# A planner that orders a four-layer graph network: urgency classes replaced by the longest chain behind each step

## The chip, the cores and the metric

One core of one Trainium2 chip runs the whole program. The metric is the device time of one execution, in microseconds (us); lower is better.

## The reference, cut to what matters

`x` is 4096 x 128, `adj` is 4096 x 4096, all float32. Four layers follow each other, each with a residual:

```python
h = relu(layernorm(x));  x = x + L0(h, adj)   # relu(D^-1/2 (adj+I) D^-1/2 (h W) + b), D = row sums of adj+I
h = relu(layernorm(x));  x = x + L1(h, adj)   # hyperbolic: norms, artanh, tanh per row, adj @ tangent, relu of it
h = relu(layernorm(x));  x = x + L2(h, adj)   # D^-1/2 (adj+I) D^-1/2 h W^T + b
h = relu(layernorm(x));  x = x + L3(h, adj)   # relu(adj @ (h W))
```

The heavy part is four products of the same 4096 x 4096 matrix with a 4096 x 128 one. A layer's input in any row block needs only that row block of the layer before it, but its product needs all row blocks.

## The kernel before, in words

**Tiles.** The matrix is cut into 8 x 8 tiles of 512 x 512, a row block being called a slab. `TILE_ORDER` lists 202 visits to tiles; a visit (i, c, jobs) loads tile (i, c) (1 MB) into one of 7 slots of `raw` and serves one or two jobs: a job is a product of the tile with slab c of one layer's input, added up for slab i in one of four accumulators in PSUM. Many visits serve two layers at once, for example (0 "end", 1 "part"). In layer 0, 28 further loads (`piece`) bring the tiles above the diagonal by rows for the row sums.

**Units.** Each visit is two units of 1024 columns, numbered u = 0 to 403. float32 precision is kept by splitting: ScalarE rounds the unit (`hi`, line 622), VectorE subtracts (`lo`, line 772), and TensorE does three products for each 512 columns, hi by s_hi, lo by s_hi, hi by s_lo (lines 1092 to 1095), so six matmuls for a unit of one job and twelve for one of two jobs. `hi` and `lo` have four buffers each (SPLIT = 4), so `hi` of unit u waits for unit u - 4 on TensorE.

**The steps between layers.** When all of a slab's tiles are in: `sum` (VectorE, accumulator to SBUF, lines 1030 and 1032), `turn` (TensorE, by the weights, line 1115, or a transposition in layer 1), `x` (VectorE, lines 796 to 816), `stats` (VectorE, line 776), `ln` (GpSimd, a power, lines 1187 and 1189), `h` (ScalarE, line 645), then `s_hi` (ScalarE) and `s_lo` (VectorE, line 1019), which the next layer's units wait for. Between layers 0 and 1 there is more: `turn_h` (line 1149), `hT`, `times_w` (line 1162), `m`, and, for the groups of slabs 4 to 7, 2 to 3 and 0 to 1, a chain called the hyperbolic one: `hyp2` (VectorE), `logs` (ScalarE, line 721), `hyp3`, `htanh` (line 725), `hyp4`, `hyp4pow` (GpSimd, line 1220), `logs_sum` (line 728), `hyp5` (line 926), and for each slab `mul` (ScalarE, line 735), `bias` (VectorE, line 1053), `s_hi` (line 677), `s_lo`. Layer 1 ends with `relu`, `postpow`, `post`, `tanh` ahead of its `x`. Slabs finish layers 0 and 2 in the order 7 to 0, and layers 1 and 3 in the order 0 to 7. In layer 3 `x` is followed by `send`, the store of the slab.

**The planner.** `plan()` (line 235) runs in Python when the kernel is built and writes out one order of steps for each engine. It declares each step with its engine, the steps that it waits for and a cost in us from the table `US` (line 221), then plays the steps forward: of all engines it takes the one that can start earliest, and on it one of the steps that are ready at that moment. An engine never idles in this play while a step of its is ready, and no step is interrupted. The same play gives out the 7 slots and the loads: the loads keep their fixed order `LOADS`, a slot comes free when the second `lo` of its tile, or its piece, is done. On the chip each engine runs its list strictly in order, with waits on semaphores.

**Which of the ready steps.** Each step has an urgency. `hi`, `lo`, `unit` and `piece` have (1, place of their tile in the order of loads); every other step has 0. The lowest urgency goes first, then the one that was ready first:

```python
urgency_of = lambda name: (0, 0) if total[name][1] == 0 else total[name][1]
name = min((n for n in names if waiting[n][1] <= at), key=lambda n: (urgency_of(n), waiting[n][1]))
```

So any ready step between layers goes ahead of any ready `hi`, `lo` or unit.

Of the kernel before, what the change touches and what calls it, by code (L numbers as in the profile page):

```python
# [7 lines left out]
ACT = mybir.ActivationFunctionType  # L8
# [10 lines left out]
LAST = SLABS - 1  # L19
SLOTS = 7  # L20
SPLIT = 4
BANKS = 4
STAGED = 6
# [151 lines left out]
LOADS = load_order()  # L175

RUNS = {}
# [33 lines left out]
def has_part(layer, i):  # L211
    return (layer, i, "part") in RUNS
# [22 lines left out]
def plan():  # L235
# [11 lines left out]
    def step(engine, urgency, name, *after, us=None):  # L247

        kind = (engine, name[0])
        if name[0] in IN_LINE:  # L250
            after = (*after, *([previous[kind]] if kind in previous else []))
            previous[kind] = name
        total[name] = (engine, urgency, US[name[0]] if us is None else us, after)
        left = {a for a in after if a not in ended}
        waiting[name] = [left, max([0.0] + [ended[a] for a in after if a in ended])]
        for a in left:
            follows.setdefault(a, []).append(name)
        if not left:
            open_steps[engine].append(name)
# [3 lines left out]
    def end(name, at, engine=None):  # L263
        ended[name] = at
        for other in follows.pop(name, []):
            left, ready = waiting[other]
            left.discard(name)
            if total[other][0] != engine:
                waiting[other][1] = max(ready, at + HANDOVER)
            if not left:  # L270
                open_steps[total[other][0]].append(other)

    for i in range(SLABS):
        step("DVE", 0, ("stats0", i), "consts")
        step("POOL", 0, ("ln0", i), ("stats0", i))
        step("ACT", 0, ("h0", i), ("ln0", i), *([("s_lo", 0, i - 2)] if i >= 2 else []))
        for k in range(len(PIECES[i])):
            runs = PIECES[i][k]
            load = ("piece", i, k)
            if (i, k) in BY_VECTOR:  # L280
                step("DVE", (1, LOADS.index(load)), load, ("landed", load), us=sum(0.15 + (b - a) / 965 for _, _, a, b in runs))
            else:
                step("ACT", (1, LOADS.index(load)), load, ("landed", load), us=sum(0.2 + (b - a) / 1130 for _, _, a, b in runs))
        own = ("tile", tile_at(i, i, 0))
        step("DVE", 0, ("rows", i), ("landed", own), *([("deg", i - 1)] if i else []))
        step("DVE", 0, ("row_sum", i), ("rows", i), *[("piece", i, k) for k in range(len(PIECES[i]))],
             *([("unit", 2 * tile_at(i, c, 0) + 1) for c in range(i)]))
        step("PE", 0, ("deg", i), ("row_sum", i), *([("deg1", i - 1)] if i else []))
        step("DVE", 0, ("deg1", i), ("deg", i))
        step("POOL", 0, ("dpow", i), ("deg1", i))  # L290
        step("ACT", 0, ("s_hi", 0, i), ("dpow", i), ("h0", i), us=1.3)
        step("DVE", 0, ("s_lo", 0, i), ("s_hi", 0, i), us=1.2)
    for g, (i, c, jobs, sums) in enumerate(TILE_ORDER):
        load = ("tile", g)
        at = (1, LOADS.index(load))
        eye = i == c and jobs[0][0] in (0, 2)
        if eye:
            step("POOL", 0, ("eye", g), ("rows", i) if jobs[0][0] == 0 else ("landed", load))
        for u in (2 * g, 2 * g + 1):
            step("ACT", at, ("hi", u), ("landed", load), *([("eye", g)] if eye else []), *([("unit", u - SPLIT)] if u >= SPLIT else []),  # L300
                 *([("hi", u - 1)] if u else []))
            step("DVE", at, ("lo", u), ("hi", u), *([("lo", u - 1)] if u else []))
# [9 lines left out]
            step("PE", at, ("unit", u), *after, us=JOB * len(jobs) + SUMS * sums)  # L312
    for layer in range(LAYERS):
        for n, i in enumerate(FINISH[layer]):
# [4 lines left out]
            if has_part(layer, i):  # L319
                step("ACT", 0, ("part", layer, i), ("unit", 2 * RUNS[layer, i, "part"][-1] + 1),  # L320
                     *([("sum", layer - 1, i)] if layer else []))
            step("DVE", 0, ("sum", layer, i), last, *([("part", layer, i)] if has_part(layer, i) else []),
                 *([("turn", *two_back)] if two_back else []))
            step("PE", 0, ("turn", layer, i), ("sum", layer, i), *([("x", *before_n)] if n and layer == 0 else []),
                 *([("x", *two_back)] if two_back and layer else []), us=0.8 if layer == 1 else 1.2)
            if layer == 1:
                step("ACT", 0, ("relu", 1, i), ("turn", 1, i))
                step("POOL", 0, ("postpow", 1, i), ("relu", 1, i))
                step("DVE", 0, ("post", 1, i), ("postpow", 1, i))
                step("ACT", 0, ("tanh", 1, i), ("post", 1, i))  # L330
            step("DVE", 0, ("x", layer, i), ("tanh" if layer == 1 else "turn", layer, i), us=0.7 if layer == 3 else 1.9)
            if layer == 3:
                step("ACT", 0, ("send", 3, i), ("x", 3, i))
                continue
            step("DVE", 0, ("stats", layer, i), ("x", layer, i))
            step("POOL", 0, ("ln", layer, i), ("stats", layer, i))
# [6 lines left out]
            step("ACT", 0, ("h", layer, i), ("ln", layer, i), *two_before, us=2.9 if layer == 0 else 1.7)  # L343
            if layer == 0:
                step("PE", 0, ("turn_h", 0, i), ("h", 0, i), *([("hT", *before_n)] if n else [("deg1", LAST)]))
                step("ACT", 0, ("hT", 0, i), ("turn_h", 0, i), *([("times_w", *before_n)] if n else []))
                step("PE", 0, ("times_w", 0, i), ("hT", 0, i), *([("dot", *before_n)] if n else [("row_sum", LAST)]))
                step("ACT", 0, ("m", 0, i), ("times_w", 0, i), *([("s_lo", 1, FINISH[0][n - STAGED])] if n >= STAGED else []))
                step("DVE", 0, ("dot", 0, i), ("m", 0, i))
            else:  # L350
                step("ACT", 0, ("s_hi", layer + 1, i), ("h", layer, i), ("unit", uses(layer - 1, i) - 1))
                step("DVE", 0, ("s_lo", layer + 1, i), ("s_hi", layer + 1, i))
    for q, (s0, width) in enumerate(GROUPS):
        slabs = range(s0 + width - 1, s0 - 1, -1)
        own = [("dot", 0, s) for s in slabs]
        step("DVE", 0, ("hyp1", q), *[("h", 0, s) for s in slabs], *([("hyp5", q - 1)] if q else []))
        step("POOL", 0, ("hyp1pow", q), ("hyp1", q))
        step("DVE", 0, ("hypm", q), *[("m", 0, s) for s in slabs], ("hyp1", q))
        step("POOL", 0, ("hypmpow", q), ("hypm", q), ("hyp1pow", q))
        step("DVE", 0, ("hyp2", q), ("hyp1pow", q), ("hypm", q))  # L360
        step("ACT", 0, ("logs", q), ("hyp2", q))
        step("DVE", 0, ("hyp3", q), ("logs", q), ("hypmpow", q), ("hyp2", q))
        step("ACT", 0, ("htanh", q), ("hyp3", q))
        step("DVE", 0, ("hyp4", q), ("htanh", q), *own)
        step("POOL", 0, ("hyp4pow", q), ("hyp4", q))
        step("ACT", 0, ("logs_sum", q), ("hyp4pow", q))
        step("DVE", 0, ("hyp5", q), ("logs_sum", q))
        for s in slabs:
            step("ACT", 0, ("mul", s), ("hyp5", q))
            step("DVE", 0, ("bias", s), ("mul", s))  # L370
            step("ACT", 0, ("s_hi", 1, s), ("bias", s))
            step("DVE", 0, ("s_lo", 1, s), ("s_hi", 1, s))
# [14 lines left out]
    def put_away(n, at):  # L387
        b = slot[n]
        held[b], emptied[b] = None, at + HANDOVER
        emptied_of[b] = n  # L390
    end("consts", 10.0)
    urgency_of = lambda name: (0, 0) if total[name][1] == 0 else total[name][1]
    while True:
        load_more()
        best = None
        for e, names in open_steps.items():
# [3 lines left out]
            name = min((n for n in names if waiting[n][1] <= at), key=lambda n: (urgency_of(n), waiting[n][1]))  # L400
# [7 lines left out]
        free[e] = at + total[name][2]  # L408
# [851 lines left out]
```

## Time and profile before

| | |
|---|---|
| median of 3 runs | 938.36 us (936.8 to 938.96) |
| the profiled execution's own time | 937.99 us |
| its span, first to last instruction | 936.2 us |
| TensorE busy | 826.5 us (88%) |
| VectorE busy | 692.5 us (74%) |
| ScalarE busy | 619.6 us (66%) |
| GpSimd busy | 162.1 us (17%) |
| mean granted TensorE clock | 0.968 of full |

The profiled execution's time is 1.8 us over its span; that much lies around the first and last instruction. PE is TensorE, DVE is VectorE, ACT is ScalarE, POOL is GpSimd. In a row of the trace in order of time, the number in brackets is how long the engine sat idle just before, with what released it.

### The profile page before, as it was taken

To read this page: it belongs to the slowest core of one execution; us is meant where nothing else is said; L and a number is where in the kernel's file an instruction comes from. 1 tells how busy PE (TensorE), PEld (TensorE's weight loads), DVE (VectorE), ACT (ScalarE), POOL (GpSimd) and SP (SyncE) were. 2 spreads that over 40 slices of the span, in tenths; PEclk is the share of its full clock that TensorE was granted. 3 is DMA by queue.
4 is the path that set the end of the run, shared out by engine and by line. 5 is a ranking of instruction groups with operands and counts; after the bars stand their busy time and mean duration, and the time that the engine had idled before them with its cause. 6 is when DMAs were issued, how large, how long until landed. Compare 5 with 4: busy or idle time off the path is not lost.

```text
span 936.2 us, 10864 instructions
## 1 busy us (share of the span) xinstructions
PE 826.5 (88%) x3680; PEld 675.4 (72%) x3680; DVE 692.5 (74%) x1263; ACT 619.6 (66%) x1033; POOL 162.1 (17%) x176
## 2 busy tenths in 40 slices
PE   0399999989874999898799999979699999999998
PEld 0277788877653887676578888858488888788886
DVE  5775867779887866888886566579955655699996
ACT  4778976647996755878766645477644544577774
POOL 3212212111232100203221111043300200000000
PEclk9989999999995999989999999999899999999999
DMA  9999998767471465677676555569356555599990
GB/s 376 421 422 422 420 403 307 265 227 273 175 280 69 156 235 194 270 279 266 264 270 225 181 224 207 198 226 381 125 212 224 192 208 193 203 379 379 387 373 23
DMA packets 34760, 246.54 MB, mean 263 GB/s; under 512 B 3856, under 2 KB 3984, under 8 KB 5136
## 3 DMA queue, kind: packets, MB, share of 16 engines
q1 hardware_dynamic: 33552, 243.74, 68.5%
q10 hardware_dynamic: 1152, 2.10, 0.6%
q8 instruction: 29, 0.48, 0.2%
q14 instruction: 27, 0.22, 0.1%
HBM read 243.73 MB, written 2.10 MB: 263 GB/s over the span
## 4 chain that ended last, share of the span: by engine, by line
PE 67%; DVE 16%; ACT 7%; issue 4%; POOL 3%; DMA 3%; SPq 0%; ACTq 0%; POOLq 0%; DVEq 0%
PE acc L1092 20%; PE acc L1095 20%; PE acc L1094 20%; DVE lo L772 7%; PE m_ps L1074 4%; ACT hi L622 2%; DVE stats L776 2%; DMA raw<-adj_tiles 2%; ACT h L645 1%; PE o_ps L1074 1%; DVE relu_o L796 1%; ACT staged L735 1%; POOL raw L1208 1%; DMA bias<-biases 1%; ACT raw L629 1%
## 5 line engine op out<-in xcount | busy, mean ns | idle before, releaser
L772 DVE TENSOR_TENSOR lo<-raw,hi 128x1024 fp32r<-128x1024 f32 x404 | 486.9, 1230 | 168.8 <-ACT hi L622 162.2
L622 ACT CAST hi<-raw 128x1024 fp32r<-128x1024 f32 x404 | 416.8, 1050 | 237.3 <-PE acc L1095 231.8
L1092 PE MATMUL acc<-hi,s_hi 128*128 128x512 f32 x1024 | 413.2, 404 | 49.7 <-DVE lo L772 34.5
L1094 PE MATMUL acc<-lo,s_hi 128*128 128x512 f32 x1024 | 405.2, 396 | 0.0
L1095 PE MATMUL acc<-hi,s_lo 128*128 128x512 f32 x1024 | 405.1, 396 | 0.0
L1092 PEld LDWEIGHTS acc<-hi,s_hi 128*128 128x128 f32 x1024 | 196.6, 192 | 101.0 <-DVE lo L772 45.8
L1095 PEld LDWEIGHTS acc<-hi,s_lo 128*128 128x128 f32 x1024 | 196.0, 191 | 42.4
L1094 PEld LDWEIGHTS acc<-lo,s_hi 128*128 128x128 f32 x1024 | 196.9, 192 | 39.9
L1208 POOL TENSOR_TENSOR raw<-raw,ident 128x128 f32<-128x128 f32 x64 | 50.3, 815 | 175.4 <-DMA raw<-adj_tiles 98.6
L645 ACT ACTIVATE h<-x,ln_bias,ln_scale 128x128 f32<-128x128 f32 x128 | 52.7, 483 | 38.7 <-POOL ln_bias L1189 37.1
L1187 POOL TENSOR_TENSOR ln_scale<-var_eps,minus_half 128x4 f32<-128x4 f32 x24 | 34.5, 1437 | 188.6 <-DVE minus_mean L786 188.6
L629 ACT ACTIVATE raw<-raw 128x2048 f32<-128x2048 f32 (+3 forms) x35 | 46.1, 1319 | 3.3 <-DMA raw<-adj_rows 3.3
L1074 PE MATMUL m_ps<-hi,mean_r 128*128 128x512 f32 x84 | 34.2, 407 | 2.3 <-DVE lo L772 2.3
L1074 PE MATMUL m_ps<-lo,mean_r 128*128 128x512 f32 x84 | 33.9, 404 | 0.0
L1135 PE MATMUL h_ps<-ones,hT 128*128 128x1 f32 x64 | 8.5, 254 | 27.0 <-DVE hT L988 27.0
L1135 PEld LDWEIGHTS h_ps<-ones,hT 128*128 128x128 f32 x64 | 9.1, 208 | 27.6 <-issue 27.0
L776 DVE BATCH_NORM_STATS2 stats<-x 128x6 f32<-128x128 f32 x128 | 27.9, 281 | 0.9
L1115 PE MATMUL o_ps<-w,o_sb 128*128 128x128 f32 x128 | 18.3, 289 | 9.6 <-DVE o_sb L1030 8.9
L1115 PEld LDWEIGHTS o_ps<-w,o_sb 128*128 128x128 f32 x128 | 17.3, 200 | 11.8 <-DVE o_sb L1030 9.8
L1019 DVE TENSOR_TENSOR s_lo<-h,s_hi 128x512 fp32r<-128x512 f32 x16 | 11.0, 690 | 18.2 <-ACT s_hi L681 18.2
L1213 POOL TENSOR_TENSOR scale_d<-deg,minus_half 128x4 f32<-128x4 f32 x8 | 11.8, 1471 | 73.3 <-DVE deg L1005 61.4
L1183 POOL TENSOR_TENSOR rstd<-var_eps,minus_half 128x4 f32<-128x4 f32 x8 | 15.3, 1912 | 48.9 <-DVE minus_mean L786 48.9
(130 smaller groups left out, 511.3 us busy)
## 6 DMA issues: line engine op xcount, KB each, us to landing
raw<-adj_tiles SPq DMA_DIRECT2D x202, 1024.0 KB, 4.9
raw<-adj_rows SPq DMA_DIRECT2D x28, 1024.0 KB, 10.6
x<-x_rows SPq DMA_DIRECT2D x1, 2048.0 KB, 7.6
out_rows<-x ACTq DMA_DIRECT2D x8, 256.0 KB, 4.4
w<-weights SPq DMA_DIRECT2D x1, 256.0 KB, 7.7
bias<-biases SPq DMA_DIRECT2D x1, 192.0 KB, 8.1
```

Of the source, the lines that this page charges most:

```text
L622: nc.scalar.copy(hi[:, u % SPLIT, :], raw[:, SLOT[n], hh * UNIT:(hh + 1) * UNIT]).then_inc(hi_ready, 1)
L629: last = nc.scalar.activation(run, run, ACT.Copy, accum_out=above[:, i, e, s:s + 1])
L645: last = nc.scalar.activation(h[p % 2][:, k:k + 1, :], rows(x, i, k), ACT.Relu, bias=ln_bias[:, p % SLABS, k:k + 1], scale=ln_scale[:, p % ...
L772: nc.vector.tensor_tensor(lo[:, u % SPLIT, :], src, hi[:, u % SPLIT, :].bitcast(FP32), ALU.subtract).then_inc(lo_ready, 1)
L776: last = nc.vector.bn_stats(stats[:, k, :], rows(x, i, k))
L1074: last = nc.tensor.matmul(row_ps[i % SUM_BANKS], mean_r[:], part_of[:, t * SLAB:(t + 1) * SLAB], start=g == SUMMED[i][0] and hh == 0 and t ...
L1092: nc.tensor.matmul(acc[bank][:], s_hi[layer % 2][:, j, :], a, start=run not in started, stop=False)
L1094: nc.tensor.matmul(acc[bank][:], s_hi[layer % 2][:, j, :], b, start=False, stop=False)
L1095: last = nc.tensor.matmul(acc[bank][:], s_lo[layer % 2][:, j, :], a, start=False, stop=ends)
L1115: last = nc.tensor.matmul(to[:, k, :], src[:, k * P:(k + 1) * P], w[:, layer, :], start=k == 0, stop=k == TILES - 1)
L1187: nc.gpsimd.tensor_tensor(ln_scale[:, at, :], var_eps[:, at, :], minus_half[:], ALU.pow).then_inc(scale_ready, 1)
L1208: last = nc.gpsimd.tensor_tensor(spot, spot, ident[:], ALU.add)
```

## The change

The urgency goes out of every declaration. After all steps are declared, and before they are played forward, the steps are put in an order in which each stands behind those that it waits for, and gone through from the last to the first: `rest[name]` is the step's own planned cost plus the largest `rest` among the steps that wait for it (plus 0.06 us where that one is on another engine). Of the ready steps an engine takes the one with the largest `rest`, then the one that was ready first. Tiles, their order, the order of loads, costs, dependencies and every instruction stay; the edges include those from unit to unit, from slab to slab of one kind of step, and those of accumulators and buffers, but not the slots of `raw`.

```diff
-    def step(engine, urgency, name, *after, us=None):
+    def step(engine, name, *after, us=None):
...
-        total[name] = (engine, urgency, US[name[0]] if us is None else us, after)
+        total[name] = (engine, US[name[0]] if us is None else us, after)
...
-        step("DVE", 0, ("stats0", i), "consts")
+        step("DVE", ("stats0", i), "consts")
...
-            step("ACT", at, ("hi", u), ("landed", load), *([("eye", g)] if eye else []), *([("unit", u - SPLIT)] if u >= SPLIT else []),
+            step("ACT", ("hi", u), ("landed", load), *([("eye", g)] if eye else []), *([("unit", u - SPLIT)] if u >= SPLIT else []),
...
+    line, rest, left = [], {}, {n: len(v[0]) for n, v in waiting.items()}
+    ready = ["consts"] + [("landed", n) for n in LOADS]
+    while ready:
+        name = ready.pop()
+        line.append(name)
+        for other in follows.get(name, []):
+            left[other] -= 1
+            if not left[other]:
+                ready.append(other)
+    for name in reversed(line):
+        longest = max([rest[other] + (HANDOVER if total[other][0] != total.get(name, [None])[0] else 0.0) for other in follows.get(name, [])] + [0.0])
+        rest[name] = longest + (total[name][1] if name in total else 0.0)
     end("consts", 10.0)
-    urgency_of = lambda name: (0, 0) if total[name][1] == 0 else total[name][1]
...
-            name = min((n for n in names if waiting[n][1] <= at), key=lambda n: (urgency_of(n), waiting[n][1]))
+            name = min((n for n in names if waiting[n][1] <= at), key=lambda n: (-rest[n], waiting[n][1]))
```

## Rows read from the trace of the kernel before

**Rows 1.** The page: busy time, share of the span and instructions of each engine.
```profile
PE 826.5 (88%) x3680; PEld 675.4 (72%) x3680; DVE 692.5 (74%) x1263; ACT 619.6 (66%) x1033; POOL 162.1 (17%) x176
```

**Rows 2.** Busy time by stretch: stretch, length, engines, clock, DMA share, GB/s.
```profile
222.00:298.00 76.00, 52.04 (x261) 42.42 (x260) 65.90 (x197) 63.22 (x174) 20.04 (x16) 0.86 0.55 206
...
298.00:365.00 67.00, 66.63 (x303) 55.17 (x302) 45.53 (x107) 41.23 (x77) 6.82 (x5) 0.98 0.49 173
...
365.00:411.00 46.00, 38.32 (x161) 29.76 (x160) 40.07 (x102) 37.27 (x68) 7.07 (x5) 0.93 0.65 251
411.00:478.00 67.00, 55.68 (x229) 42.82 (x228) 56.64 (x109) 52.30 (x109) 16.10 (x15) 0.95 0.74 273
...
478.00:606.00 128.00, 128.00 (x572) 106.03 (x571) 81.25 (x147) 71.68 (x145) 19.31 (x24) 1.00 0.58 212
...
645.00:679.00 34.00, 24.96 (x107) 19.58 (x106) 33.18 (x81) 21.13 (x32) 13.27 (x15) 0.90 0.56 201
```

**Rows 3.** TensorE's waits over the whole span: us in total, times, longest.
```profile
PE acc L1092 <- DVE lo L772: 34.5, 27, 3.4
...
PE h_ps L1149 <- ACT h L645: 11.3, 1, 11.3
PE o_ps L1115 <- DVE o_sb L1030: 8.9, 2, 5.5
```

**Rows 4.** The hyperbolic chain of slabs 4 to 7, in order of time: VectorE.
```profile
268.50 0.17 DVE L872 TENSOR_SCALAR hyp<-nrm 128x16 f32<-128x16 f32 x1
...
274.07 0.17 DVE L888 TENSOR_TENSOR hyp<-hyp,nrm 128x16 f32<-128x16 f32 x1
...
288.40 0.24 DVE L926 RECIPROCAL hyp<-hyp 128x16 f32<-128x16 f32 x1
...
291.23 4.56 DVE L1053 SCALAR_TENSOR_TENSOR staged<-hyp_b,hyp,staged 128x128 f32<-128x128 f32 x16 [1.42 <-ACT staged L735]
...
298.08 2.50 DVE L1019 TENSOR_TENSOR s_lo<-staged,s_hi 128x512 fp32r<-128x512 f32 x4 [0.41 <-ACT s_hi L677]
```

**Rows 5.** The same chain: ScalarE.
```profile
271.31 1.28 ACT L721 ACT_TABLE_LOAD   x1
...
276.26 1.28 ACT L725 ACT_TABLE_LOAD   x1
...
297.38 2.16 ACT L677 CAST s_hi<-staged 128x512 fp32r<-128x512 f32 x4
```

**Rows 6.** The same chain: GpSimd.
```profile
280.99 2.90 POOL L1220 TENSOR_TENSOR hyp<-hyp,half 128x16 f32<-128x16 f32 x1 [9.43 <-DVE hyp L917]
```

**Rows 7.** `x` and `stats` of slab 0 of layer 1 in one go on VectorE.
```profile
429.59 1.14 DVE L813 SCALAR_TENSOR_TENSOR x<-relu_o,hyp,x 128x128 f32<-128x128 f32 x4
430.76 0.87 DVE L776 BATCH_NORM_STATS2 stats<-x 128x6 f32<-128x128 f32 x4
```

**Rows 8.** TensorE in order of time, behind them.
```profile
433.50 0.80 PE L1092 MATMUL acc<-hi,s_hi 128*128 128x512 f32 x1 [2.41 <-DVE lo L772]
```

**Rows 9.** Two stretches of 5 us behind an idle of 3.2 us: matmuls and granted clock.
```profile
397.00:402.00 5.00, 4.99 (x12) 3.92 (x13) 4.83 (x12) 1.05 (x1) 0.00 (x0) 0.50 0.72 287
402.00:407.00 5.00, 4.77 (x20) 3.53 (x18) 2.89 (x9) 4.41 (x11) 0.00 (x0) 0.93 0.91 342
```

**Rows 10.** The power of `ln` on GpSimd, at two places.
```profile
288.57 1.01 POOL L1187 TENSOR_TENSOR ln_scale<-var_eps,minus_half 128x4 f32<-128x4 f32 x1 [4.68 <-DVE minus_mean L786]
...
372.60 1.91 POOL L1187 TENSOR_TENSOR ln_scale<-var_eps,minus_half 128x4 f32<-128x4 f32 x1 [35.56 <-DVE minus_mean L786]
```

**Rows 11.** VectorE, the group of all `lo`: busy, mean ns, idle before.
```profile
L772 DVE TENSOR_TENSOR lo<-raw,hi 128x1024 fp32r<-128x1024 f32 x404 | 486.9, 1230 | 168.8 <-ACT hi L622 162.2
```

**Rows 12.** The end of the program: the last `turn` and the last `x`.
```profile
931.88 1.16 PE L1115 MATMUL h_ps<-w,o_sb 128*128 128x128 f32 x8 [0.79 <-DVE o_sb L1032]
...
933.07 0.69 DVE L816 SCALAR_TENSOR_TENSOR x<-h_ps,x 128x512 f32<-128x512 f32 x1 [1.25 <-PE h_ps L1115]
```

**Rows 13.** TensorE alone, 96 to 198.5 us: busy, clock, DMA share, GB/s.
```profile
96.00:198.50 102.50, 102.01 (x460) 1.00 0.89 343
```

More of the change, by code:

```diff
@@ L252, in step @@
             previous[kind] = name
-        total[name] = (engine, urgency, US[name[0]] if us is None else us, after)
-        left = {a for a in after if a not in ended}
-        waiting[name] = [left, max([0.0] + [ended[a] for a in after if a in ended])]
-        for a in left:
+        total[name] = (engine, US[name[0]] if us is None else us, after)
+        waiting[name] = [set(after), 0.0]
+        for a in after:
             follows.setdefault(a, []).append(name)
-        if not left:
-            open_steps[engine].append(name)
     follows = {}
@@ L280, in plan @@
             if (i, k) in BY_VECTOR:
-                step("DVE", (1, LOADS.index(load)), load, ("landed", load), us=sum(0.15 + (b - a) / 965 for _, _, a, b in runs))
+                step("DVE", load, ("landed", load), us=sum(0.15 + (b - a) / 965 for _, _, a, b in runs))
             else:
-                step("ACT", (1, LOADS.index(load)), load, ("landed", load), us=sum(0.2 + (b - a) / 1130 for _, _, a, b in runs))
+                step("ACT", load, ("landed", load), us=sum(0.2 + (b - a) / 1130 for _, _, a, b in runs))
@@ L284, in plan @@
         own = ("tile", tile_at(i, i, 0))
-        step("DVE", 0, ("rows", i), ("landed", own), *([("deg", i - 1)] if i else []))
-        step("DVE", 0, ("row_sum", i), ("rows", i), *[("piece", i, k) for k in range(len(PIECES[i]))],
+        step("DVE", ("rows", i), ("landed", own), *([("deg", i - 1)] if i else []))
+        step("DVE", ("row_sum", i), ("rows", i), *[("piece", i, k) for k in range(len(PIECES[i]))],
              *([("unit", 2 * tile_at(i, c, 0) + 1) for c in range(i)]))
-        step("PE", 0, ("deg", i), ("row_sum", i), *([("deg1", i - 1)] if i else []))
@@ L289, in plan @@
[L289 to L292, printed above, removed]
+        step("PE", ("deg", i), ("row_sum", i), *([("deg1", i - 1)] if i else []))
+        step("DVE", ("deg1", i), ("deg", i))
+        step("POOL", ("dpow", i), ("deg1", i))
+        step("ACT", ("s_hi", 0, i), ("dpow", i), ("h0", i), us=1.3)
+        step("DVE", ("s_lo", 0, i), ("s_hi", 0, i), us=1.2)
@@ L293, in plan @@
     for g, (i, c, jobs, sums) in enumerate(TILE_ORDER):
         load = ("tile", g)
-        at = (1, LOADS.index(load))
         eye = i == c and jobs[0][0] in (0, 2)
         if eye:
-            step("POOL", 0, ("eye", g), ("rows", i) if jobs[0][0] == 0 else ("landed", load))
+            step("POOL", ("eye", g), ("rows", i) if jobs[0][0] == 0 else ("landed", load))
         for u in (2 * g, 2 * g + 1):
-            step("ACT", at, ("hi", u), ("landed", load), *([("eye", g)] if eye else []), *([("unit", u - SPLIT)] if u >= SPLIT else []),
+            step("ACT", ("hi", u), ("landed", load), *([("eye", g)] if eye else []), *([("unit", u - SPLIT)] if u >= SPLIT else []),
@@ L311, in plan @@
                 after.append(("row_sum", i - SUM_BANKS))
-            step("PE", at, ("unit", u), *after, us=JOB * len(jobs) + SUMS * sums)
+            step("PE", ("unit", u), *after, us=JOB * len(jobs) + SUMS * sums)
     for layer in range(LAYERS):
@@ L319, in plan @@
             if has_part(layer, i):
[L320 removed]
+                step("ACT", ("part", layer, i), ("unit", 2 * RUNS[layer, i, "part"][-1] + 1),
                      *([("sum", layer - 1, i)] if layer else []))
[L322 removed]
+            step("DVE", ("sum", layer, i), last, *([("part", layer, i)] if has_part(layer, i) else []),
                  *([("turn", *two_back)] if two_back else []))
[L324 removed]
+            step("PE", ("turn", layer, i), ("sum", layer, i), *([("x", *before_n)] if n and layer == 0 else []),
                  *([("x", *two_back)] if two_back and layer else []), us=0.8 if layer == 1 else 1.2)
             if layer == 1:
[L327 to L331, printed above, removed]
+                step("ACT", ("relu", 1, i), ("turn", 1, i))
+                step("POOL", ("postpow", 1, i), ("relu", 1, i))
+                step("DVE", ("post", 1, i), ("postpow", 1, i))
+                step("ACT", ("tanh", 1, i), ("post", 1, i))
+            step("DVE", ("x", layer, i), ("tanh" if layer == 1 else "turn", layer, i), us=0.7 if layer == 3 else 1.9)
             if layer == 3:
[L333 removed]
+                step("ACT", ("send", 3, i), ("x", 3, i))
                 continue
[L335 to L336 removed]
+            step("DVE", ("stats", layer, i), ("x", layer, i))
+            step("POOL", ("ln", layer, i), ("stats", layer, i))
             p = SLABS + post_no(layer, i) - 2
@@ L342, in plan @@
                 two_before = [("s_lo", p // SLABS, FINISH[p // SLABS - 1][p % SLABS])]
-            step("ACT", 0, ("h", layer, i), ("ln", layer, i), *two_before, us=2.9 if layer == 0 else 1.7)
+            step("ACT", ("h", layer, i), ("ln", layer, i), *two_before, us=2.9 if layer == 0 else 1.7)
             if layer == 0:
[L345 to L349, printed above, removed]
-            else:
-                step("ACT", 0, ("s_hi", layer + 1, i), ("h", layer, i), ("unit", uses(layer - 1, i) - 1))
-                step("DVE", 0, ("s_lo", layer + 1, i), ("s_hi", layer + 1, i))
+                step("PE", ("turn_h", 0, i), ("h", 0, i), *([("hT", *before_n)] if n else [("deg1", LAST)]))
+                step("ACT", ("hT", 0, i), ("turn_h", 0, i), *([("times_w", *before_n)] if n else []))
+                step("PE", ("times_w", 0, i), ("hT", 0, i), *([("dot", *before_n)] if n else [("row_sum", LAST)]))
+                step("ACT", ("m", 0, i), ("times_w", 0, i), *([("s_lo", 1, FINISH[0][n - STAGED])] if n >= STAGED else []))
+                step("DVE", ("dot", 0, i), ("m", 0, i))
+            else:
+                step("ACT", ("s_hi", layer + 1, i), ("h", layer, i), ("unit", uses(layer - 1, i) - 1))
+                step("DVE", ("s_lo", layer + 1, i), ("s_hi", layer + 1, i))
     for q, (s0, width) in enumerate(GROUPS):
@@ L355, in plan @@
         own = [("dot", 0, s) for s in slabs]
[L356 to L367, printed above, removed]
+        step("DVE", ("hyp1", q), *[("h", 0, s) for s in slabs], *([("hyp5", q - 1)] if q else []))
+        step("POOL", ("hyp1pow", q), ("hyp1", q))
+        step("DVE", ("hypm", q), *[("m", 0, s) for s in slabs], ("hyp1", q))
+        step("POOL", ("hypmpow", q), ("hypm", q), ("hyp1pow", q))
+        step("DVE", ("hyp2", q), ("hyp1pow", q), ("hypm", q))
+        step("ACT", ("logs", q), ("hyp2", q))
+        step("DVE", ("hyp3", q), ("logs", q), ("hypmpow", q), ("hyp2", q))
+        step("ACT", ("htanh", q), ("hyp3", q))
+        step("DVE", ("hyp4", q), ("htanh", q), *own)
+        step("POOL", ("hyp4pow", q), ("hyp4", q))
+        step("ACT", ("logs_sum", q), ("hyp4pow", q))
+        step("DVE", ("hyp5", q), ("logs_sum", q))
         for s in slabs:
[L369 to L372, printed above, removed]
+            step("ACT", ("mul", s), ("hyp5", q))
+            step("DVE", ("bias", s), ("mul", s))
+            step("ACT", ("s_hi", 1, s), ("bias", s))
+            step("DVE", ("s_lo", 1, s), ("s_hi", 1, s))
     emptied, emptied_of = [0.0] * SLOTS, [None] * SLOTS
@@ L407, in plan @@
         order[e].append((at, name))
-        free[e] = at + total[name][2]
+        free[e] = at + total[name][1]
         end(name, free[e] + (0.2 if e == "PE" else 0.0), e)
```

8 lines of the change are left out of this document (4 added, 4 removed).

## The prediction, made before the changed kernel was run

> **What bounds the kernel now.** I read the page first [rows 1]: TensorE is busy for 826.5 of 936.2 us, so at most 109.7 us can be won by any reordering, and its own work is the floor. No instruction is added or removed, so a gain can come only out of that idle time. A part of it lies ahead of the first unit, with the first loads and the first slab's row sums; these hang on the transfers, and I cost their change at nothing. Then I cut the span into stretches [rows 2]. From 298 to 365 us and from 478 to 606 us TensorE is full (66.6 of 67 and 128 of 128 us): there most visits serve two jobs, a unit takes TensorE about 2.7 us and VectorE one `lo` of 1.23 us [rows 11]. Where a unit has one job, it takes TensorE half of that, 1.36 us by the planner's table, and `lo` fills 90% of VectorE. Every further VectorE step in such a stretch pushes a `lo` back. These are the stretches with idle time: 24.0 us in 222 to 298, 7.7 in 365 to 411, 11.3 in 411 to 478, 9.0 in 645 to 679 (each its length less TensorE's busy time) [rows 2]. The view of TensorE's waits names the releasers [rows 3]: `lo` for 34.5 us in 27 waits, one wait of 11.3 us on an `h`, and 8.9 us on two `sum`s. So what matters is which step VectorE and ScalarE take when a `lo` or `hi` and a step between layers are both ready.
>
> **What the change does to the order.** Units hang on each other, so the `rest` of a `lo` is all of TensorE's work from its unit on. A step between layers has the `rest` of the unit that needs its slab, plus its own chain. So the step goes ahead of a `lo` only if its chain is longer than TensorE's work up to that unit. Urgent chains keep their rank or gain it over other slabs'; chains with slack yield.
>
> **Term 1, the hyperbolic chain of slabs 4 to 7.** This chain releases the two-job units at about 297 us, and its group of four slabs is needed first. Its obstructions can be read off [rows 4, 5, 6]. `hyp2` gives its first result at 268.67, the table load of `logs` starts at 271.31: 2.6 us, in which ScalarE did slab 3's `h` and a `hi`. `hyp3` ends at 274.24, the table load of `htanh` starts at 276.26: 2.0 us of `hi`. The power ends at 283.89, `hyp5` starts at 288.40: 4.5 us, of which 0.5 are `logs_sum` and the rest slab 2's `sum`, `x`, `stats` and two `lo`. The first quarter of `bias` ends at 292.4 (291.23 plus 4.56 / 4), `s_hi` of slab 7 starts at 297.38: 5.0 us, three other `mul` and slab 2's `h`. Together 13.6 us. All of these have a smaller `rest` than the chain. A step that has begun is not interrupted, so I leave about 0.5 us (half a `hi` or `lo`) at each of the four places: -12. Bounds: 0 (other slabs' steps that begin just ahead of it block it as before) and -16.8 (the idle there that is not `lo`'s, 11.3 + 5.5 [rows 3]).
>
> **Term 2, slabs 2 and 3 behind it.** These now yield, with some 49 us of TensorE work until their unit against a chain of 35 by the planner's table. But on a TensorE that is full from 298 to 365 us [rows 2] `turn_h` is never picked over a unit before its slack is zero; then whatever blocks the rest of the chain is lost. Its VectorE and ScalarE steps, some eight each, meet a `lo` or `hi` half the time: 16 x 0.5 x half of about 1.1 = 4.4 us, less the 1.36 us of the first job of the consuming unit, which runs meanwhile: +3. Bounds: 0 and +7 (all of the 16 half blocked, 8.8, less 1.4).
>
> **Term 3, 365 to 411 us.** The chain of slab 0 is as long as TensorE's work here, so it had priority and keeps it. VectorE is 40.1 of 46 us busy. Slab 1's later steps, now done early with slack, may be put off into it: +1. Bounds: -7.7 (all the idle gone) and +4 (`x` and `stats` of slab 1 move in whole, twice the 2.0 us that such a pair shows [rows 7]).
>
> **Term 4, 411 to 478 us.** Now `x` and `stats` run in one go from 429.6 to 432.2, behind it a `lo` is late, and TensorE idles 2.41 us up to 433.50 [rows 7, 8]. Slabs 0 to 2 of layer 1 have slack here, so a `lo` will be picked between the two, and part of the work moves behind 478, where VectorE is free for 47 of 128 us. VectorE has 10.4 of 67 us free here, so not all goes: -4. Bounds: 0 and -11.3.
>
> **Term 5, 645 to 679 us.** Four slabs finish at once and all their steps go ahead of the `lo`s; VectorE is busy for 33.2 of 34 us. Only slab 7 is needed first; `x` and `stats` of slabs 6, 5 and 4 can slip into two-job units: -5. Bounds: 0 and -9.0.
>
> **Term 6, chains that become just in time.** As in term 2, slabs 4 to 6 of layer 1 and 3 to 0 of layer 2 finish beside a full TensorE and have their `turn` put off until the slack is zero. Their chains are short and most have the first job of the consumer as a cover: 7 x 0.3 = +2. Bounds: 0, and +8 (a whole `turn` of 1.16 us [rows 12] late each time).
>
> **Term 7, the clock.** After the idle of 3.2 us the twelve matmuls to 402 us ran at a granted clock of 0.50, the lower level, and 20 in the next 5 us at 0.93 [rows 9]: 4.99 / 12 against 4.77 / 20 is 0.42 against 0.24 us for a matmul, about 2 us for such an idle. One or two fewer of them: -2. Bounds: -5 and 0.
>
> **Term 8, the end.** Today each `turn` of layer 3 goes in front of a unit. With the new rule those of slabs 2 to 7 have a tiny `rest` and may all wait for the last unit. The end now takes a `sum`, a `turn` of 1.16 and an `x` of 0.69 [rows 12], about 3 us. Six turns, each waiting for the `x` of two slabs before, take three such rounds, 6 us more, and TensorE has saved some 5 turns of 0.9 to 1.16 us before: +2. Bounds: 0 (they fill small gaps) and +6 (the turns saved nothing).
>
> **Term 9, GpSimd.** The power of `ln` took 1.01 us at 288.57 and 1.91 us at 372.60, beside `lo`s [rows 10]. More `lo`s will stand beside critical powers: +1. Bounds: 0 and +4 (four critical slabs at 0.9). The Trainium skill, "SBUF — State Buffer", section "SBUF: two separate sides", says that GpSimd and a VectorE operation with two SBUF inputs exclude each other for the whole instruction. `lo` has two such inputs; by that rule a power can be held up by a `lo` of 1.23 us, and my estimate of the term would be 4 x 0.6 = 2.4 in place of 1, and of the time 925.4. The two rows agree with it, though they do not show which of the two waited.
>
> The pieces of layer 0 get a little less priority, and a late piece holds a slot. From 96 to 198.5 us TensorE is busy for 102.0 of 102.5 us while the DMA queues are busy for 0.89 of the time [rows 13], so the loads have room there, and I cost this at 0; what hides it is TensorE's own backlog, and without it each late load would cost up to its 2.5 us (the planner's figure).
>
> **The sum.** -12 + 3 + 1 - 4 - 5 + 2 - 2 + 2 + 1 = -14. Against the profiled execution's own 937.99 us this is 924.0. The median, 938.36, stands 0.4 us higher, which I neglect.
>
> **Rivals.**
> - *Forecast, net gain with part given back*: 924, its own range 914 to 936. Chance 0.57.
> - *Full gain*: the chains find room anyway, since an engine never idles with a step ready. Terms 2, 6 and 8 are zero: 924 - 7 = 917, and 912 if term 3 takes 5 of its idle. For it: VectorE is idle for a quarter of the span [rows 1]. Against it: TensorE, which carries `turn`, `turn_h` and `times_w`, is not. Chance 0.16.
> - *Slower, by just-in-time starts on TensorE*: `rest` counts the length of a chain, not who else is in its way. Nine chains end this way: slabs 2 and 3 of layer 0, three of layer 1, four of layer 2, and the end as a ninth. The gains (terms 1, 4, 5, 7) are 23 us, so it decides from a mean lateness of 2.6 us for each. At 3.5 us it costs 31 and the time is 938 + 8 = 946. For it: the full stretches of rows 2; the old order started them at once. Against it: a late chain outranks everything, and blocks are a `lo` or `hi` long. Chance 0.2.
> - *The order hardly changes*: because `rest` is dominated by the units, or because gain and loss cancel: 938. Against it: rows 4 to 6 show steps with plainly smaller `rest` in front of the chain. Chance 0.07.
>
> **How the numbers follow.** The likeliest case gives 924. The range 911 to 939 takes in the full gain and the unchanged case and leaves out most of the slower one. About 0.2% (1.9 us) is what a measurement of this kernel can tell from no change. Faster: 0.57 + 0.16 = 0.73; same 0.07; slower 0.20.
>
> **What would show it.** `s_lo` of slab 7 of layer 1 about 12 us earlier, near 287, with the wait of 11.3 us on `h` at line 1149 gone or below 6; the waits on `lo` down from 34.5 to about 25; new waits of TensorE on `s_lo` or of `turn_h` and `turn` on their inputs in the stretches that are full now; several turns of layer 3 behind the last unit. I am wrong on term 1 if slab 7's `s_lo` moves by under 6 us; on terms 2 and 6 if the full stretches stay full; and as a whole if the idle time of TensorE grows.

## The result, and the profile after

| | before | changed |
|---|---|---|
| median | 937.93 us (4 runs) | 925.85 us (925.49 to 926.38, 4 runs) |
| ratio, 95% interval | | 0.9872 (0.9855 to 0.9889) |
| profiled execution, its span | 937.99, 936.2 us | 926.01, 924.2 us |
| mean granted TensorE clock | 0.968 | 0.978 |

The kernel became 1.3% faster, 12.1 us on the medians and 12.0 on the spans. The page of the changed kernel, engines as in [rows 1]:

```profile
PE 828.0 (90%) x3680; PEld 674.2 (73%) x3680; DVE 694.6 (75%) x1263; ACT 621.8 (67%) x1033; POOL 160.2 (17%) x176
```

The counts are the same and so is the work. TensorE's idle time fell by 13.5 us, from 109.7 to 96.2, and its busy time rose by 1.5. Its waits in the changed kernel (us in total, times, longest; lines are 7 higher than before, so L1099 is L1092 and L779 is `lo`) answer to [rows 3]:

```profile
PE acc L1099 <- DVE lo L779: 22.1, 23, 3.5
...
PE acc L1099 <- DVE s_lo L1026: 14.1, 11, 3.5
```

The waits on `lo` fell from 34.5 to 22.1 us and the one of 11.3 us on `h` is gone. In their place stands a kind that was not on the list before: 11 waits, 14.1 us, on the `s_lo` of a later layer. The reader should keep both lines apart, for the experiments do. Two longer waits are left out here: they lie ahead of the first unit, where TensorE waits for the first slab, 27.0 and 12.3 us before and 18.0 and 19.5 after, so they nearly cancel.

**A ledger by units.** TensorE runs the same 404 units in the same order in every kernel here, so the start of a unit is a clock that all of them share. Counting the matmuls of L1092 (L1099), two for each job of a unit, gives the start of each unit in each trace. The table has start times in us, and in the last columns how far the kernel is ahead (-) or behind (+) the one before. E1 is the first experiment below. How much such a difference says can be read from E5 and E6 below, whose order on TensorE and VectorE is that of before up to units 156 and 263. On the way there E5 stays within 0.4 us of before, but E6 lies between 2.4 us ahead and 1.8 us behind. So a difference of 1 or 2 us between two single traces is not sure.

```
unit   before  changed     E1    changed     E1
  82    230.5    229.1  227.1      -1.4    -3.3
 102    297.0    288.5  285.8      -8.5   -11.1
 104    305.0    295.7  293.4      -9.3   -11.6
 128    365.1    356.6  355.8      -8.4    -9.3
 152    412.2    403.4  399.5      -8.8   -12.7
 180    464.8    444.7  441.7     -20.1   -23.1
 194    499.3    487.7  479.8     -11.6   -19.5
 248    629.6    611.8  604.5     -17.8   -25.1
 262    648.8    636.0  627.6     -12.8   -21.2
 270    675.3    651.3  642.9     -24.1   -32.5
 278    698.8    680.5  669.2     -18.4   -29.6
 332    826.6    815.1  795.6     -11.5   -31.0
 403    929.6    917.4  898.8     -12.1   -30.8
```

So the changed kernel is 20 us ahead at unit 180 and 24 us at unit 270, and half of that is lost again each time: 8.5 us up to unit 194, 5 from 248 to 262, and 12.6 from 270 to 332. The one from 248 to 262 is nearly as large in E1 (3.9 us), and no run isolates it.

**Where it was won.** The hyperbolic chain of slabs 4 to 7, VectorE, in the changed kernel, to be laid beside [rows 4]:

```profile
283.52 0.24 DVE L933 RECIPROCAL hyp<-hyp 128x16 f32<-128x16 f32 x1
...
290.64 1.28 DVE L1026 TENSOR_TENSOR s_lo<-staged,s_hi 128x512 fp32r<-128x512 f32 x2
```

and ScalarE, beside [rows 5]:

```profile
284.96 3.61 ACT L742 ACTIVATE staged<-staged,hyp 128x128 f32<-128x128 f32 x12 [0.86 <-DVE hyp L943]
288.48 1.12 ACT L684 CAST s_hi<-staged 128x512 fp32r<-128x512 f32 x2
```

`hyp5` (the reciprocal) starts 4.9 us earlier than the 288.40 before. `s_hi` of slab 7 comes after three `mul` in place of four and an `h`, at 288.48 against 297.38. The first `s_lo` is done at 291.3 against 298.8: 7.5 us. It could have been more: `s_hi` of slab 7 is done at about 289.1, but VectorE takes slab 2's `x` (288.87 to 290.72) ahead of `s_lo`.

In layer 1, `x` and `stats` of slab 0, which ran in one go in [rows 7], now have a `lo` between them on VectorE:

```profile
447.07 1.14 DVE L820 SCALAR_TENSOR_TENSOR x<-relu_o,hyp,x 128x128 f32<-128x128 f32 x4
448.13 1.22 DVE L779 TENSOR_TENSOR lo<-raw,hi 128x1024 fp32r<-128x1024 f32 x1
449.26 0.87 DVE L783 BATCH_NORM_STATS2 stats<-x 128x6 f32<-128x128 f32 x4
```

**Where it was given back.** One case in full, layer 2's slab 1, in the stretch that was full before. TensorE's `turn` of the slab, then VectorE, GpSimd, ScalarE, and the matmul that waited:

```profile
778.58 1.06 PE L1122 MATMUL o_ps<-w,o_sb 128*128 128x128 f32 x8
...
791.00 0.50 PE L1099 MATMUL acc<-hi,s_hi 128*128 128x512 f32 x1 [1.83 <-DVE s_lo L1026]
```
```profile
779.92 1.22 DVE L779 TENSOR_TENSOR lo<-raw,hi 128x1024 fp32r<-128x1024 f32 x1 [1.50 <-ACT hi L629]
781.06 1.12 DVE L803 SCALAR_TENSOR_TENSOR relu_o<-o_ps,scale_d,bias 128x128 f32<-128x128 f32 x4
...
784.41 1.22 DVE L779 TENSOR_TENSOR lo<-raw,hi 128x1024 fp32r<-128x1024 f32 x1
786.55 1.23 DVE L779 TENSOR_TENSOR lo<-raw,hi 128x1024 fp32r<-128x1024 f32 x1 [0.92 <-ACT hi L629]
...
790.26 0.69 DVE L1026 TENSOR_TENSOR s_lo<-h,s_hi 128x512 fp32r<-128x512 f32 x1 [2.48 <-ACT s_hi L688]
```
```profile
784.58 1.91 POOL L1194 TENSOR_TENSOR ln_scale<-var_eps,minus_half 128x4 f32<-128x4 f32 x1 [40.63 <-DVE minus_mean L793]
786.57 1.26 POOL L1196 TENSOR_TENSOR ln_bias<-minus_mean,ln_scale 128x4 f32<-128x4 f32 x1
```

The `turn` ends at 779.6, its `x` starts at 781.06, behind a `lo`: 1.4 us. GpSimd's two steps of `ln` take 3.2 us, where the table `US` has 1.8; each of them starts just behind the start of a `lo`. `s_lo` ends at 790.9, and TensorE, through with the first job of the unit, has waited since 789.2. The chain has two blocks of 1.4 us against the plan, and the `turn` had been started too late to take them in.

The wait is 1.83 us, but from unit 318 to unit 320 the kernel loses 3.7 us (14.6 ahead, then 10.9). Behind the wait TensorE ran at the lower of its two clock levels for a while: busy, matmuls, clock, engines as in [rows 2].

```profile
792.20:795.60 3.40, 3.40 (x9) 2.68 (x9) 1.46 (x2) 1.04 (x1) 0.00 (x0) 0.50 0.66 186
```

In E6 TensorE has the same wait of 1.83 us at unit 318, up to 801.70, its clock stays at 1.00 from there to 808.00, and unit 318 loses 2.2 us. So the other 1.5 us are the clock's. In the changed kernel each of the eleven stretches at 0.50 between the first unit and the last begins near a wait of 1.2 us or more; not every such wait has one.

### The profile page after: what moved, and what is told of

It reads as the page before. It is cut to its first block, busy times and chain, and to the rows that moved or that the text cites. A ratio compares the mean times of both kernels' runs of the same rounds, so it can differ in the third digit from the quotient of the medians.

```text
span 924.2 us, 10863 instructions
## 1 busy us (share of the span) xinstructions
PE 828.0 (90%) x3680; PEld 674.2 (73%) x3680; DVE 694.6 (75%) x1263; ACT 621.8 (67%) x1033; POOL 160.2 (17%) x176
## 4 chain that ended last, share of the span: by engine, by line
PE 42%; DVE 9%; ACT 3%; issue 2%; POOL 2%; ACTq 0%; POOLq 0%; DVEq 0%
PE acc L1099 14%; PE acc L1102 14%; PE acc L1101 14%; DVE lo L779 3%; ACT hi L629 1%; DVE stats L783 1%; DVE relu_o L803 1%; POOL ln_scale L1194 1%; ACT h L652 1%; DVE x L809 1%; POOL ln_bias L1196 1%; DVE s_lo L1026 0%; DVE x L820 0%; DVE mv L787 0%; PE h_ps L1122 0%
## 5 line engine op out<-in xcount | busy, mean ns | idle before, releaser
L779 DVE TENSOR_TENSOR lo<-raw,hi 128x1024 fp32r<-128x1024 f32 x404 | 488.6, 1230 | 152.0 <-ACT hi L629 141.7
L1099 PE MATMUL acc<-hi,s_hi 128*128 128x512 f32 x1024 | 413.0, 403 | 60.9 <-DVE s_lo L1022 24.7
L1099 PEld LDWEIGHTS acc<-hi,s_hi 128*128 128x128 f32 x1024 | 196.7, 192 | 116.1 <-issue 31.4
L1194 POOL TENSOR_TENSOR ln_scale<-var_eps,minus_half 128x4 f32<-128x4 f32 x24 | 37.1, 1546 | 216.8 <-DVE minus_mean L793 216.8
L1215 POOL TENSOR_TENSOR raw<-raw,ident 128x128 f32<-128x128 f32 x64 | 45.2, 736 | 87.1 <-DVE hT L995 58.4
L1220 POOL TENSOR_TENSOR scale_d<-deg,minus_half 128x4 f32<-128x4 f32 x8 | 9.6, 1195 | 98.9 <-DVE deg L1012 86.2
L1233 POOL TENSOR_TENSOR sq<-sq,above_zero 128x8 f32<-128x8 f32 x8 | 3.7, 465 | 131.9 <-ACT s_lo L641 131.9
```

The source lines that it names most:

```text
L779: nc.vector.tensor_tensor(lo[:, u % SPLIT, :], src, hi[:, u % SPLIT, :].bitcast(FP32), ALU.subtract).then_inc(lo_ready, 1)
L1099: nc.tensor.matmul(acc[bank][:], s_hi[layer % 2][:, j, :], a, start=run not in started, stop=False)
L1194: nc.gpsimd.tensor_tensor(ln_scale[:, at, :], var_eps[:, at, :], minus_half[:], ALU.pow).then_inc(scale_ready, 1)
L1215: last = nc.gpsimd.tensor_tensor(spot, spot, ident[:], ALU.add)
```

## The experiments

Each is the changed kernel with another key for the choice of a step; tiles, loads and instructions stay. All were timed against the kernel before, 4 to 12 times each, and the ratios are to it. `old(n)` is the old urgency, `UNITS_OF` are `hi`, `lo`, `unit` and `piece`, and `stage(n)` is the layer behind which a step stands (-1: row sums and the first layer norm).

### E1: the old rule on TensorE alone

```diff
-key=lambda n: (-rest[n], waiting[n][1])
+key=lambda n: (old(n), waiting[n][1]) if e == 'PE' else ((-rest[n], 0), waiting[n][1])
```

> The changed kernel, but TensorE alone picks by the old rule: a ready turn, turn_h, times_w or deg always goes ahead of a unit. VectorE, ScalarE and GpSimd keep the longest chain. Theory (just-in-time starts on TensorE cost some 7 us): the eleven waits of TensorE on s_lo line L1026's counterpart, 14.1 us in the changed kernel, fall below 6 us, the stretch from unit 278 to unit 332, where the changed kernel gave back 7 us, gives back none, and the time is 919 (916 to 922). Rival (the late s_lo come from x, stats and h that VectorE and ScalarE put off by the same rule): the waits stay above 11 us and the time is 925 to 927.

Measured: 907.74 us, ratio 0.9682 (0.9662 to 0.9701). TensorE's waits:

```profile
PE acc L1105 <- DVE lo L785: 20.2, 20, 3.7
...
PE acc L1105 <- DVE s_lo L1032: 5.0, 9, 1.5
```

The waits on `s_lo` fell from 14.1 to 5.0 us, and from unit 278 to 332 the run loses nothing (ledger). Its stretch between those two units, busy and length, against the same units of the changed kernel, busy 129.03 of 134.60 us:

```profile
669.20:795.60 126.40, 126.23 (x573) 104.78 (x572) 80.17 (x120) 65.87 (x78) 13.64 (x16) 1.00 0.59 215
```

The theory had the sign and the place, and was 11 us too modest. The rival falls: VectorE, ScalarE and GpSimd still choose by the longest chain, and most of the late `s_lo` are gone.

Not all of the 18 us are waits. TensorE's busy time is 819.7 us here against 828.0 in the changed kernel, with the same 3680 instructions, and its idle time 85.7 against 96.2. From the first unit on it was busy for 24.2 us at a granted clock of 0.50, against 36.8 us in the changed kernel; at half the clock the 12.6 us less are worth about 6 us, by my estimate. With the waits went a part of the slow stretches behind them.

### E2: the longest chain on TensorE alone

```diff
+key=lambda n: (old(n), waiting[n][1]) if e != 'PE' else ((-rest[n], 0), waiting[n][1])
```

> The reverse of the run before: only TensorE picks by the longest chain, the other engines by the old urgency. Theory: no gain is left, since all of it came from VectorE and ScalarE, and the late turns cost: 941 (938 to 946), with the waits of TensorE on lo back above 30 us and several turns of layer 3 behind the last unit. Rival (the order on TensorE has a part in the gain, as it takes units while other engines catch up): 930 to 937.

Measured: 947.17 us, ratio 1.0097 (1.0077 to 1.0116), 6 us above what the theory took and outside its range. Waits of TensorE:

```profile
PE acc L1105 <- DVE lo L785: 37.9, 25, 7.3
```

By the ledger it is 13.7 us behind at unit 266, where four slabs of layer 2 finish together: their turns were put off and then came close together, and the `x` and `stats` of three of them, first on VectorE, kept the `lo`s away from 657 to 669 us, for which TensorE waited 7.3 us. The rule on TensorE by itself is a loss, and the gain of the change comes from the other engines.

### E3: the two classes kept, longest chain within the steps between layers

```diff
+key=lambda n: (old(n), -rest[n], waiting[n][1]) if n[0] not in UNITS_OF else (old(n), 0.0, waiting[n][1])
```

> The two classes are kept on every engine (a step between layers goes ahead of any hi, lo, piece or unit), and only among the steps between layers does the longest chain decide. Theory: the rank among slabs is what freed the hyperbolic chain of slabs 4 to 7 (of 13.6 us of blocks about 9 were other slabs' h, sum, x, stats and mul), so s_lo of slab 7 still comes 7 to 10 us earlier; the gains where a lo goes ahead of x and stats (411 to 478 and 645 to 679 us) are gone, and so are the just-in-time waits: 929 (926 to 932). Rival (the gain is from lo and hi going first): s_lo of slab 7 moves by under 4 us and the time is 935 to 938.

Measured: 929.47 us (927.73 to 934.66), ratio 0.9916 (0.9891 to 0.9942). The time is as the theory had it, but `s_lo` did not move by the 7 to 10 us that it gave as the reason. VectorE between the end of the power (285.7) and the first `s_lo`:

```profile
287.98 0.69 DVE L813 SCALAR_TENSOR_TENSOR x<-relu_o,x 128x512 f32<-128x512 f32 x1
288.59 0.25 DVE L939 RECIPROCAL hyp<-hyp 128x16 f32<-128x16 f32 x1
...
294.65 0.68 DVE L1032 TENSOR_TENSOR s_lo<-staged,s_hi 128x512 fp32r<-128x512 f32 x1
```

The first `s_lo` ends at 295.3, only 3.4 us earlier than before, since slab 2's `x` (with its `relu_o`, from 286.83) was taken just ahead of `hyp5`: in this key it stands ahead of every `lo`, in the changed kernel it does not, and there it comes behind `hyp5` and the first two `bias`. So in this trace rank among the slabs gives less than half of the 7.5 us, and by my reading the rest needs the slack of slabs 2 and 3 to yield to `lo` and `hi`. But the profiled execution took 934.66 us, 5.2 over the median, and is only 3.3 us ahead of the one before, where the ratio says 7.9. Where the other 4.6 us of a usual execution come from stays open: this trace neither shows nor excludes that they are the theory's.

### E4, E5, E6: the rule for one stage at a time

```diff
+def key(n, new):
+    if n[0] in UNITS_OF or stage(n) in new:
+        return (1, -rest[n])
+    return (0, 0.0)
...
+key=lambda n: (*key(n, (0,)), waiting[n][1])      # E5: (1,), E6: (2, 3)
```

> Only the steps between layers 0 and 1 (and the units) are ranked by the longest chain; steps of layers 1, 2 and 3 and those of the first layer norm and row sums go first as before. Theory: the whole saving up to unit 152, 8.8 us in the changed kernel, stays, and nothing else: 929 (927 to 931). Rival (the saving at slab 7 is paid back later because slabs 3 to 0 of layer 0 have slipped): 933 to 938.

> Only the steps between layers 1 and 2 (and the units) are ranked by the longest chain; all others as before. In the changed kernel the time won over the kernel before grew from 7.5 us at unit 156 to 20 at unit 180, fell to 11.6 at unit 194, grew by 6 up to unit 248 and fell by 5 up to unit 262. Theory (the parts add up, as each stretch ends on a full TensorE): 938.6 less 4.1 and less 1.2, so 933 (930 to 936), with the same rise and fall in the ledger by units. Rival (the layer-1 gain needs the room that the earlier finish of layer 0 gave): 936 to 940.

> Only the steps of layers 2 and 3 (and the units) are ranked by the longest chain. In the changed kernel this part won 5.6 us from unit 262 to unit 278 and gave back 6.9 us from there to unit 332. Theory: 938.6 + 1, so 939 (936 to 941), with waits of TensorE on s_lo of 1 to 2 us at units 274, 288, 302, 318 and 320 to 332. Rival (the give-back is an echo of the changes in layers 0 and 1, not of this rule): 933 (930 to 935).

Measured: E4 930.43 us, ratio 0.9924 (0.9903 to 0.9945); E5 931.45 us, 0.9934 (0.9919 to 0.9948); E6 935.80 us, 0.9977 (0.9964 to 0.9990). E4 is 9.3 us ahead at unit 104 and keeps 7.8 to the end, as the theory had it. E5 is 12.9 ahead at unit 180, 3.2 at unit 194, 9.3 at 248, 4.0 at 260: the same rise and fall as in the ledger above, now with layer 1 alone. E6 is 11.8 ahead at unit 270 and 2.4 at unit 332, with the waits on `s_lo` in the places named:

```profile
PE acc L1115 <- DVE s_lo L1042: 7.3, 5, 1.8
```

E6's theory (939) missed by 3 us and its rival (933) by 3 too; but a give-back of 9.4 us after unit 270 is there, against 12.6 in the changed kernel, so most of it is this rule's and no echo. The three gains add up to 15.5 us by their ratios, the change has 12.0. The ledger shows an overlap: E5 wins 2.5 us between units 262 and 274, where E6 wins 9.7 and the changed kernel, with both, 9.4.

### E8, E10, E11: which turns cost

The changed kernel, with TensorE's steps of only some layers going first again:

```diff
+key=lambda n: ((0, 0.0) if e == 'PE' and n[0] not in UNITS_OF and stage(n) in (2, 3) else (1, -rest[n]), waiting[n][1])
```

E10 has (-1, 0) and E11 has (1,) there.

> The changed kernel, but on TensorE the turns of layers 2 and 3 go ahead of the units as before; everything else by the longest chain. Theory: the give-back from unit 278 to unit 332 (6.9 us) and some 4 us of that from unit 262 to unit 278 are just-in-time turns: 915 (912 to 918), so over half of what separates the changed kernel from the run with the old rule on all of TensorE. Rival (that run's 18 us came from layers 0 and 1, and moved the late stretches with it): 921 to 926.

> The changed kernel, but on TensorE deg, turn, turn_h and times_w of layer 0 go first as before. Against the changed kernel the run with the old rule on all of TensorE had won 2.6 us at unit 102 and 3.9 at unit 152. Theory: 4 us of the 18 are layer 0's: 922 (919 to 924), with no wait of 1.2 us at unit 122 and the stretch from unit 128 to unit 152 again over 3 us shorter than in the kernel before. Rival (slabs 3 to 0 of layer 0 have slack enough, and it is layer 1 that counts): 925 to 927.

> The changed kernel, but on TensorE the turns of layer 1 go first as before. Theory: the give-back from unit 180 to unit 194, 8.4 us, falls to about 4, as in the run with the old rule on all of TensorE (3.6), and the rest stays: 922 (919 to 924). Rival (the give-back is the load of four slabs' relu, tanh, x and stats, which come at once wherever the turn is): 925 to 927.

Measured: E8 916.53 us, ratio 0.9777 (0.9762 to 0.9791); E10 921.01, 0.9820 (0.9802 to 0.9838); E11 920.79, 0.9818 (0.9804 to 0.9832). Against the change's 0.9872 these are some 9, 5 and 5 us of gain, and 19 together, near the 18 that E1 has. All three theories hold on the time. In E8 the stretch from unit 278 to 332 is 1.4 us ahead in place of 6.9 behind. In E11 the give-back from unit 180 to 194 is 3.6 us in place of 8.5; that remainder, equal to E1's, is the crowd of four slabs' steps that the rival named. In E10 the wait at unit 122 is gone, but the side steps are done ahead of it, so from unit 104 to 122 it loses 1.2 us where the changed kernel gained 0.8; it wins its time after unit 128, 3.4 us up to unit 152. By then it is 2.5 us ahead of the changed kernel; most of its other 3 us come from unit 262 to unit 320, in layer 2, so the split by layers is not as clean as the sum.

### E9: three microseconds of head start on TensorE

```diff
+key=lambda n: (-rest[n] - (3.0 if e == 'PE' and n[0] not in UNITS_OF else 0.0), waiting[n][1])
```

> The changed kernel, but on TensorE alone every step that is not a unit counts 3 us more than the chain behind it. Theory (such a step is started with no slack, and the blocks behind it are a few us): a start 3 us earlier takes in most of what the old rule on TensorE gave, 18 us: 911 (908 to 915), with the give-back from unit 278 to unit 332 (6.9 us in the changed kernel) below 1.5 us. Rival (what helps is a turn as early as possible, since its x and stats then fall into VectorE's free time): 917 to 922.

Measured: 912.48 us, ratio 0.9733 (0.9719 to 0.9746). The stretch from unit 278 to 332 loses nothing (24.6 ahead, then 25.9), so 3 us cover the blocks of layer 2's chains. The 5 us to E1 lie elsewhere: 4.1 of them are there by unit 194 and 5.0 by unit 262. I put them down to the crowd of four slabs' steps on VectorE and ScalarE, where an earlier turn still helps; no run shows that by itself.

### E7: E1 with 3 us more for every step between layers on the other engines

```diff
+key=lambda n: (old(n), waiting[n][1]) if e == 'PE' else ((-rest[n] - (3.0 if n[0] not in UNITS_OF else 0.0), 0), waiting[n][1])
```

> TensorE by the old rule, the other engines by the longest chain with 3 us added to every step between layers, as a start on the blocks that a chain's length does not count. Theory: the waits on s_lo that the run without the margin still has, 5.0 us in 9, shrink below 2 us and a few us of lo waits stay: 905 (901 to 909). Rival (3 us more priority puts x and stats in front of lo again and costs as much as it wins): 908 to 913.

Measured: 909.17 us, ratio 0.9693 (0.9676 to 0.9709), the same as E1 within the intervals. No wait on a later layer's `s_lo` is left among its largest, and the waits on `lo` are back up:

```profile
PE acc L1105 <- DVE lo L785: 26.2, 23, 3.0
```

What one kind of wait lost the other won, as its rival said. E1 is the version to keep: it beats the kernel before by 3.2% and the changed one by about 18 us.

## Why the prediction was right, and where its terms were off

It forecast 924 us and the time was 925.85, which is well inside the range but owes its closeness to luck, as the terms show; the likeliest case, a net gain with part given back, is the one that happened. The terms, by the ledger:

- **Term 1**, -12: 7.9 us between units 82 and 104, and 7.5 at `s_lo`. The mechanism held. The four places were read rightly, but what was taken off for steps that cannot be interrupted, 0.5 us each, was too little: slab 3's `h` still stood in front of `htanh`, ScalarE did three `mul` ahead of the first `s_hi`, and VectorE slab 2's `x` ahead of the first `s_lo`.
- **Term 2**, +3: 0.9 us from unit 104 to 128, with a wait of 1.2 at unit 122. Over-sized, though 2 us are near what a single trace can tell.
- **Term 3**, +1: -0.4 from 128 to 152. E1 and E10 win over 3 us there, so slab 1's steps had indeed been put off into it, and the forecast of nearly nothing was the net of a gain and that loss.
- **Term 4**, -4: -2.8 from unit 152 to 194, as a gain of 11.3 and a loss of 8.5. The net was near; that it would swing so far was not seen, and the gain alone is as large as the bound of -11.3.
- **Not costed**: -1.2 from 194 to 262 (again a gain of 6.2 and a loss of 5.0), and -1.4 up to unit 82, about as much as a single trace can tell.
- **Term 5**, -5: -5.6 from unit 262 to 278. That the net fits is chance: the stretch won 11.3 us up to unit 270, more than the term's bound of -9.0, and lost 5.7 again up to unit 278.
- **Term 6**, +2: 6.9 us from unit 278 to 332 alone. This is the term that was mis-sized most. I had taken 0.3 us for each chain, the blocks of about 1.6 less the first job of the consumer. The case of slab 1 shows 1.8 us in spite of that job: the planner's `ln` is 1.8 us and the chip's was 3.2, on top of the `lo` of 1.4. It cost 3.7 us with the slower clock behind it, which the term left out too. The rivals' point of decision, a mean lateness of 2.6 us, was not reached, but the mechanism of the slower rival was there and worth 18 us (E1). Its count was off: slabs 2 and 3 of layer 0, three of layer 1 and four of layer 2 are nine, and the end is a tenth, so it decides from 2.3 us, and 18 over ten chains is 1.8.
- **Term 7**, -2: the mean clock rose from 0.968 to 0.978. From the first unit on TensorE was busy for 41.1 us at a granted clock of 0.50 before and for 36.8 after; at half the clock that is 2 us less, by my estimate, as forecast. It is part of the figures above, not beside them, and TensorE's whole busy time did not fall but rose by 1.5 us, for which I have no reason.
- **Term 8**, +2: from unit 332 to the last instruction the spans have 109.6 us before and 109.1 after. Six turns did gather around the last units, from 911 us on, two of them behind the last unit; but TensorE had saved as much before.
- **Term 9**, +1: the power of `ln` has a median of 1912 ns after against 1377 before, over the same 24. More of them stand beside a `lo` now: 13 of the 24 take 1.9 us or more where 10 did before, and every one of these, in both traces, has a `lo` running at its start; none of the others is over 1.4 us. The slab 1 case has such a one in its chain. What this costs in time no run isolated; by the rows it is a part of term 6.

The sum came out because the errors cancelled: terms 1 and 6 came to 4.1 and 4.9 us more than I took, terms 2, 3 and 8 to 2.1, 1.4 and 2.5 us less, and the stretches that I had not costed gave 2.6; the rest (terms 4, 5, 7 and 9) comes to 1.6 us more. What was to be seen came in part: the 11.3 us wait went, the waits on `lo` fell further than to 25 us, the full stretches got waits on `s_lo`, two turns fell behind the last unit, and slab 7's `s_lo` moved by 7.5 us, over the 6 that would have refuted term 1 but short of the 12 forecast. The chances were right in that the gain and the give-back were both listed; the full-gain rival (912 to 917) would have needed the head start that E9 gives, and is what E8 and E9 then measured.

## What to carry to other kernels

A longest-chain priority counts only what stands behind a step, never who else is in the way, so on an engine that is full, as TensorE is here, it starts a side chain at zero slack, and any block is then lost. Let the full engine take its short side steps at once, and use the longest chain where the engines have room; here the same idea was worth 12 us applied everywhere and 30 us with that one exception. Whether the planned costs set to what the chip takes (3.2 us for `ln` in place of 1.8, say) would do the same as a head start was not tried. To judge such a reordering, compare start times of the same unit in two traces: the end alone showed 12 us and hid that 24 had been won and half of it lost.

## What the runs showed that was not expected

The same instruction on GpSimd takes quite different times from one place to the next, and what runs on VectorE beside it goes with the difference. The power of `ln` took from 1007 to 1919 ns in the changed kernel, with the median near the top:

```profile
L1194 POOL TENSOR_TENSOR ln_scale<-var_eps,minus_half x24: 1007/1912/1919, 14.5 to 809.6; 128x4 f32<-128x4 f32 x24
```

All 13 that took over 1.9 us had a `lo` running at their start, as the one at 784.58 above, 0.17 us behind the `lo` at 784.41; without one it took 1.0 or, in three cases, 1.4 us. The product behind it took 1.26 us at 786.57, where a `lo` had started at 786.55, against a median of 0.25. A planner that has one figure for such a step (1.8 us for the power and the product that follows) is wrong by 1.4 us in the chain that was shown, just where the order leaves no slack.
